# One maximum over both PSUM banks of a key tile in the last attention

**Trace summary.** How to read it: one execution, slowest core, us unless ns; L and a number is a source line. 1 busy time by engine, 2 the same in 40 slices (tenths; PEclk the granted TensorE clock), 3 DMA queues, 4 the chain that set the end, 5 groups by cost and what they waited for, 6 DMA issues and landing times. The chain is left out here.

```text
span 564.6 us, 9212 instructions; the slowest of 8 cores (560.2 to 564.6 us)
## 1 busy us (share of the span) xinstructions
PE 475.8 (84%) x3156; PEld 337.2 (60%) x3156; DVE 346.6 (61%) x762; ACT 243.0 (43%) x469; POOL 149.0 (26%) x248
## 2 busy tenths in 40 slices
PE   7599987500999999879738599999999999999797
PEld 7254556400699999779737576554545545444776
DVE  7389999100899999531104697777877777721342
ACT  3376751300044343444215752445665654555221
POOL 9336655000198688300010100111111111110100
PEclk9599987955899999999959799999999999999899
DMA  7700002233210000059763003100053031000610
GB/s 161 261 1 1 1 1 76 82 112 102 66 49 2 1 2 1 1 126 249 157 163 80 17 0 83 29 1 0 2 125 90 1 85 29 1 2 1 179 46 8
DMA packets 21095, 33.79 MB, mean 60 GB/s; under 512 B 5657, under 2 KB 12878, under 8 KB 21050
## 3 DMA queue, kind: packets, MB, share of 16 engines
q1 hardware_dynamic: 20650, 32.37, 21.8%
q0 software_dynamic: 400, 0.84, 0.6%
HBM read 20.43 MB, written 0.11 MB: 36 GB/s over the span
## 5 line engine op out<-in xcount | busy, mean ns | idle before, releaser
L1893 ACT ACTIVATE cross_p<-cross_s_ps 125x896 f32<-125x896 f32 x96 | 88.1, 917 | 89.9 <-PE cross_s_ps L1812 89.9
L1939 DVE TENSOR_TENSOR cross_top<-cross_a_ps,cross_top 125x448 f32<-125x448 f32 x158 | 91.0, 617 | 34.1 <-PE cross_a_ps L1770 34.1
L1364 PE MATMUL cross_s_ps<-cross_q,context_ctx_t 128*125 128x224 f32 x192 | 52.7, 368 | 32.7 <-PEq L31 32.5
L1457 POOL TENSOR_TENSOR cross_ring<-cross_ring,cross_shift 125x224 f32<-125x224 f32 x87 | 63.9, 770 | 30.2 <-ACT cross_shift L1431 16.7
L1915 POOL COPY cross_v<-all_v 125x64 f32<-125x64 f32 x96 | 22.6, 238 | 169.4 <-PE cross_o_ps L1831 169.3
L1471 DVE SCALAR_TENSOR_TENSOR cross_ring<-cross_mask,cross_s_ps 125x224 f32<-125x224 uint8 x96 | 36.5, 380 | 41.7 <-PE cross_s_ps L1364 41.7
L1399 PE MATMUL cross_o_ps<-cross_ctx_n,cross_ring 125*112 125x129 f32 x384 | 57.1, 276 | 0.7 <-ACT cross_ring L1442 0.7
L1812 PE MATMUL cross_s_ps<-cross_s_x,keys_k_x 128*125 128x448 bf16 x192 | 56.4, 376 | 0.0
L1831 PE MATMUL cross_o_ps<-cross_p,cross_v 125*20 125x224 f32 x768 | 55.2, 360 | 0.7 <-ACT cross_p L1893 0.7
L1399 PEld LDWEIGHTS cross_o_ps<-cross_ctx_n,cross_ring 125*112 125x112 f32 x384 | 52.2, 176 | 3.7 <-ACT cross_ring L1442 1.4
L1812 PE MATMUL cross_s_ps<-cross_s_y,keys_k_y 128*125 128x448 bf16 x192 | 52.0, 352 | 0.0
(11 more groups left out here) (322 smaller groups left out, 796.1 us busy)
## 6 DMA issues: line engine op xcount, KB each, us to landing
experts_w<-in_L_ffn_W SPq DMA_DIRECT2D x8, 512.0 KB, 9.3
context_ctx_t<-in_ctx_t SPq DMA_DIRECT2D x4, 750.0 KB, 11.7
cross_ctx_n<-in_ctx_n SPq DMA_DIRECT2D x4, 750.0 KB
keys_k_x<-all_k_hi SPq DMA_DIRECT2D x32, 93.8 KB
keys_k_x<-all_k_mid SPq DMA_DIRECT2D x32, 93.8 KB
cross_mask<-in_mask SPq DMA_DIRECT2D x4, 656.2 KB
keys_k_y<-all_hidden SPq DMA_DIRECT2D x4, 656.2 KB
experts_gu<-in_L_ffn_gate_up_w SPq DMA_DIRECT2D x4, 512.0 KB
```

Source lines behind the costliest of these rows:

```text
L1364: nc.tensor.matmul(s_ps[m % NS][0:KP, 0:HQ], ctx_t[:, n // 2, t, :], queries(n), start=True, stop=True).then_inc(scores, 1)
L1457: nc.gpsimd.tensor_tensor(ring[:, m % RING, :], ring[:, m % RING, :], shift[m // KT % 2][:, :], ALU.add).then_inc(shifted_p, 1)
L1893: nc.scalar.activation(p[m % NP][:, :, :], s_ps[0:KP, GU * (m % 2):GU * (m % 2) + GU, 0:GQ], ACT.Exp)\
L1939: nc.vector.tensor_tensor(top[n % 2][:, k, :], bank, top[n % 2][:, k, :], ALU.max)\
```

**Starting point.**

- time, median of 3: 566.71 us (565.93 to 568.51)
- span of the profiled execution, slowest core: 564.6 us (its cores: 560.2 to 564.6)
- PE busy: 475.8 us, 84%
- DVE busy: 346.6 us, 61%
- ACT busy: 243.0 us, 43%
- POOL busy: 149.0 us, 26%
- maxima from `a_ps` (L1939): 158 x 617 ns, 91.0 us; idle before them 34.1 us, until PE
- score matmuls of pass a (L1770) into `a_ps`: 174, 48.9 us; PE's weight loads there waited 1.8 us for DVE

**Computes.**

```python
# layer 1, cross attention: x: this layer's tokens, k = v = ctx (1500 keys of 128)
H, dh = 32, 4
proj = concat([q, k, v], axis=1) @ Wqkv + bqkv
qp, kp, vp = ...                                  # (B, T, 32 heads, 4)
scores = einsum('bqhd,bkhd->bhqk', qp, kp) / sqrt(dh)
scores = where(key_padding_mask | attn_mask, -1e9, scores)
attn = softmax(scores, axis=-1)
y = einsum('bhqk,bkhd->bqhd', attn, vp).reshape(B, T, 128)
return y @ Wo + bo
...
x = x + mamba(layernorm(x))
x = x + cross_attention_0(layernorm(x), ctx)
x = x + gelu_experts(layernorm(x))
x = x + min_gru(layernorm(x))
x = x + cross_attention_1(layernorm(x), ctx, ctx)   # the function above
x = x + silu_experts(x)
```

**Modification.** DVE's `maximum(m)` handles both banks of a tile in one instruction of 125 x 896 instead of two of 125 x 448. It waits for both matmuls of the tile, and for the maximum before it as a whole. The semaphore `maxed` counts tiles instead of banks, and PE waits once per tile ahead of both matmuls, where it waited for each bank by itself. PE's number and order of matmuls is the same.

```diff
--- before.py
+++ after.py
@@ -1760,12 +1760,11 @@
                         pe.wait_ge(prep_first, HG - HA)
                         pe.wait_ge(prep_y, HG * b + HA)
                         pe.wait_ge(k_y_in[b], KY_IN)
+                    if m >= LEAD + 1:
+                        pe.wait_ge(maxed, m)
+                    elif m >= 2:
+                        pe.wait_ge(maxed, m - 1 + (m == LEAD and LEAD % 2 == 1))
                     for k in range(GU):
-
-                        if m >= LEAD + 1:
-                            pe.wait_ge(maxed, GU * (m - 1) + k + 1)
-                        elif m >= 2:
-                            pe.wait_ge(maxed, GU * (m - 2 + (m == LEAD and LEAD % 2 == 1)) + k + 1)
                         g = GU * (n % 2) + k
                         nc.tensor.matmul(a_banks(m)[0:KP, k, 0:GQ], k_y[b % 3][:, g, KP * t:KP * t + KP],
                                          s_y[b % 3][:, g, :, :].rearrange("p h s -> p (h s)"),
@@ -1773,7 +1772,7 @@
 
                 def turn(n, k):
 
-                    pe.wait_ge(maxed, GU * KT * (n + 1))
+                    pe.wait_ge(maxed, KT * (n + 1))
                     if k:
                         pe.wait_ge(row_max, GU * n + k)
                     elif n >= 2:
@@ -1801,7 +1800,7 @@
                     if m >= 2:
                         pe.wait_ge(exped, m - 1)
                     elif m == 1:
-                        pe.wait_ge(maxed, GU * LEAD)
+                        pe.wait_ge(maxed, LEAD)
                     for side, keys_side, queries in ((0, k_x, s_x), (1, k_y, s_y)):
                         if m == 0 and side == 1:
                             norm.keep_clock(o_ps, 8)
@@ -1926,18 +1925,17 @@
 
                 def maximum(m):
                     n, t = divmod(m, KT)
-                    for k in range(GU):
-                        dve.wait_ge(a_ready, GU * m + k + 1)
-                        bank = a_banks(m)[0:KP, k, 0:GQ]
-                        if t == 0:
-
-                            if n >= 2:
-                                dve.wait_ge(turned, GU * (n - 2) + k + 1)
-                            nc.vector.tensor_copy(top[n % 2][:, k, :], bank).then_inc(maxed, 1)
-                        else:
-                            dve.wait_ge(maxed, GU * (m - 1) + k + 1)
-                            nc.vector.tensor_tensor(top[n % 2][:, k, :], bank, top[n % 2][:, k, :], ALU.max)\
-                                .then_inc(maxed, 1)
+                    dve.wait_ge(a_ready, GU * (m + 1))
+                    banks = a_banks(m)[0:KP, :, 0:GQ]
+                    if t == 0:
+
+                        if n >= 2:
+                            dve.wait_ge(turned, GU * (n - 1))
+                        nc.vector.tensor_copy(top[n % 2][:, :, :], banks).then_inc(maxed, 1)
+                    else:
+                        dve.wait_ge(maxed, m)
+                        nc.vector.tensor_tensor(top[n % 2][:, :, :], banks, top[n % 2][:, :, :], ALU.max)\
+                            .then_inc(maxed, 1)
 
                 def over_keys(n, k):
                     dve.wait_ge(turned, GU * n + k + 1)
```

**Effect.** The edit cost 0.54% of the run time.

| | before | after |
|---|---|---|
| time, median | 567.58 us (8 runs) | 570.44 us (8 runs) |
| ratio after / before | | 1.0054, 95% interval 1.0035 to 1.0074 |
| span of the profiled execution, slowest core | 564.6 us | 568.8 us (its cores: 559.5 to 568.8) |
| lead: first pass a matmul to the first pass b matmul on the shifted queries, median of 8 cores | 23.9 us (23.6 to 24.5) | 25.0 us (24.9 to 25.7) |
| loop: from there to the last such matmul | 172.8 to 172.9 us on every core | 174.6 to 174.7 us on every core |

A forecast was written before the change was run, and what follows sets the result against it. TensorE (PE) was taken to set the pace in the steady part. About 4 us of stalls from DVE's extras, 1 us for plain tiles and 1 us for the 18 tiles ahead made +5 to +6 us: 571.8 us, range 567 to 577.

The forecast's parts named there:

- The main cause: Steady loop of the last attention: a score-buffer round of 1.79 us equals the tile, so DVE work beyond 0.70 stalls PE.
- DVE's extras: Row-maxima split (1.02 us) and division between maxima: 0.3 us stall each, 0.6 a unit, about 4 us over seven units.
- Plain tiles: Loop tiles without a split or division: 1 us allowed for the round without slack.
- The 18 tiles ahead: Lead, where DVE sets the pace: a maximum waits for the one before, about 1.13 against 1.11 a tile; 1 us allowed.
- The way to the other side: Single instruction of say 1.0 us: loop keeps 0.09 slack, tiles ahead gain 2 us, about 565 us; chance of faster 0.07.

The follow-up runs named there:

- PE's part alone: Against the kernel before: DVE keeps two maxima a tile, PE waits for both ahead of both score matmuls; loop 173.8 us, lead 24.0 us.

**Why the prediction was right, and which terms were off.**

The change puts DVE's two maxima of a key tile into one instruction and lets PE wait for whole tiles; the prediction was slower, 571.8 us (567 to 577), and the kernel went from 567.6 to 570.4 us (ratio 1.0054, 1.0035 to 1.0074).

The direction and the mechanism were right; the size was not. The sum was +5 to +6 us over a time before of 566.7, and by the medians the change cost 2.9: 1.8 in the loop, where the round of PE and DVE has no slack left, and 1.1 in the lead, where each maximum waits for the one right before it (1.20 us a tile against 1.06). The range of 567 to 577 would also have held a change of nothing, so that the time fell inside it says little.

**The main cause: the round of PE and DVE through the one score buffer has no slack left, so DVE's extras between two maxima (the split of a unit's row maxima and the division) stall PE.** Right. The round was put at 0.58 + 1.09 + 0.12 = 1.79 us, from PE's first score matmul of a tile over the maximum to PE's next, and the profile after shows just these three (matmul 353.14, maximum 353.72 to 354.81, next matmul 354.93). PE's loop grew from 172.83 to 174.67 us, within 0.02 on every core: 1.8 of the 2.9 us. They sit in few places: 0.7 us behind the six splits (1.78 + 1.78 us for two tiles became 1.84 + 1.84), 0.7 us behind five divisions, 0.3 us at the first two tiles that have a single buffer, and 0.1 in other steps. With the split and the division each spread over two tiles, the steps behind the splits went back to 1.78 and 1.79 us and those behind the divisions to 1.79 and 1.82. That shows the cause, though that kernel was no faster as a whole: each unit's row of shifts then came 0.24 to 0.41 us too late on one core and 0.3 to 1.1 on another.

**Plain tiles: 1 us allowed, nothing lost.** A plain tile takes 1.78 us before and after. PE's weight loads now wait for DVE 43 times, 9.5 us in all, but the usual wait of 0.18 us is hidden behind the matmuls that still run.

**DVE's extras: mis-sized by a factor of nearly three.** The sum had 0.3 us of stall for each split and each division, 0.6 a unit, 4 us over seven units; measured were 0.11 for the split and 0.12 to 0.18 for the division, 0.2 to 0.3 a unit and 1.45 us in all. The 1.02 us of the split was read from start to start, and the first of its instructions starts 0.08 to 0.09 before the maximum ahead of it has ended, so the gap that counts is 0.93. The step ahead of it is also longer than a plain one (1.88 us, PE turns the maxima back there), so DVE's idle time there is 0.79 and not 0.70. That leaves 0.14 us, of which PE loses 0.11. The division's gap is 0.83 against 0.69: 0.14 again. There are also six splits and five divisions that a tile of pass a follows inside the loop, not seven of each.

After, division (DVE's timeline; the gap runs from 402.57, the end of the maximum, to 403.40, the start of the next):
```profile
401.48 1.09 DVE L1937 TENSOR_TENSOR cross_top<-cross_a_ps,cross_top 125x896 f32<-125x896 f32 x1 [0.92 <-PE cross_a_ps L1769]
402.49 0.20 DVE L1984 TENSOR_SCALAR cross_inv<-cross_den_ps 128x56 f32<-128x56 f32 x1
402.73 0.51 DVE L1986 RECIPROCAL cross_inv<-cross_inv 128x56 f32<-128x56 f32 x1
403.27 0.22 DVE L1989 TENSOR_TENSOR cross_out<-cross_sums,cross_inv 128x56 f32<-128x56 f32 x1
403.40 1.08 DVE L1937 TENSOR_TENSOR cross_top<-cross_a_ps,cross_top 125x896 f32<-125x896 f32 x1
```

**The first two tiles with one buffer: not in the sum.** At tile 19 DVE still has the lead's last tiles before it and PE has both banks to wait for; the two distances together went from 3.44 to 3.76 us. PE's whole-tile wait alone, with two maxima a tile, gave 3.63.

**The 18 tiles ahead: right in mechanism, near in size partly by luck.** 1 us was allowed, 1.1 measured (23.9 to 25.0). But the two pitches that the forecast gave, 1.13 us for a maximum that waits for the one just before and 1.11 before the change, make only 18 x 0.02 = 0.4 us. Measured are 1.20 and 1.06; the 1.11 was read from four maxima that follow each other at 0.54, 0.59 and 0.54 us, and where DVE sets the pace in the lead they follow at 0.53. The difference applies to fewer tiles than 18, since the first are bound by PE at its lower clock (1.2 GHz: from 317 to 327 us the granted clock was 0.50 on the slowest core, behind 5 us in which PE was busy for 2.7, and a tile took up to 1.60 us), and since the copies and the turned maxima break the chain. When the lead's odd tiles were given a maximum of their own, the same instruction followed after 1.00 us, and the lead fell to 23.1 to 24.2 us.

The Trainium skill (Vector Engine (DVE) Microarchitecture Reference, 5.2 Measured stream behaviour on trn2) gives 1.0417 ns per column and about 75 ns per instruction after queue overlap. By that 896 columns make an estimated 1.01 us and 448 an estimated 0.54; the pitches without a wait, 1.00 to 1.01 and 0.53, agree. The Trainium skill (VectorE: DVE Perf Modes, The DRAIN you can't avoid) also reports that eight copies took the same time with a semaphore after each as with one after the last, so that the semaphore costs nothing extra there. Here it is otherwise for a maximum that waits for the one before it: 1.20 us with that wait, 1.00 without, and the measurement decides.

**The two halves of the change.** With PE's whole-tile wait alone the loop took 173.8 us, 0.9 of the 1.8 us, and the end of the lead 0.2 more. With one instruction from tile 18 on and the lead as before, the lead was 23.8 us and the loop 175.0, of which 0.3 is a single gap in DVE's issue.

**The way to the other side.** The kernel would have become faster, by the forecast, with a single instruction of 1.0 us instead of 1.09. Its length was 1.09 (mean of 72: 1090 ns), so the round kept no slack.

The terms forecast 4 us of stalls, 1 of plain tiles and 1 of the lead; they measure 1.45, 0 and 1.1, and 0.3 for the first two tiles that were not in the sum. That is 2.9 us, beside 2.9 by the medians and 3.1 by the ratio.

**What to carry to other kernels.**

Two instructions on one buffer's halves are a pipeline: the second half hides the wait of the first, on the engine itself and across to the engine that refills the buffer. Before merging them, add up the round (fill, the whole instruction, release) and hold it against the time of a step; what remains is all the slack for anything else that the engine does in between, measured from the end of one instruction to the start of the next. Before moving such an extra out of the way, look who waits for its result. And where two instructions in turn each hid the other's wait, a single one that must wait for its own predecessor shows it: here 1.20 us a tile against 1.06.

**What was not expected of the hardware.**

- A DVE instruction that waits for the one just before it starts 0.11 us after that one's end in the lead (1.20 us for one of 1.09), while one that does not starts 0.08 to 0.09 before its end (1.00 to 1.01). The pair of maxima before had the other bank's instruction in between, and paid 0.53 for each of 0.61.
- PE's queue in the first step of every second unit, where it has three more waits ahead of the score matmul, lost 0.09 to 0.10 us more than in the other units (1.95 against 1.86 us; 1.88 against 1.79 with PE's part alone). Before, with slack, both took 1.79. The first step of unit 2, which has those waits and no division ahead of it, took 1.82. Whether the waits are the reason was not tried.
- A gap of 0.22 us in DVE's issue at one place cost PE 0.3 us, in the one kernel whose program differs ahead of it. Its reason stays open.
